# A two-layer graph network on one core: one-hots of four tiles in one f16 comparison, and raw weights in blocks of 256 KB

## The diff under test

- The 448 numbers of one tile (128 for the place, 320 for the key) are held four times, and every place and key is held as f16, once for each row of 64 numbers and twice side by side (`marks`). One `tensor_tensor` compares 4 x 448 = 1,792 numbers with the marks, which are broadcast over 32 pairs, and writes the one-hots of four tiles in tile order. Three buffers of 4 KB take the place of eight pairs. The f32 tables for the general way are made later, and most marks after tile 6.
- The raw weights come in blocks of 512 rows x 128 columns (256 KB, five buffers) instead of whole weights (two buffers), and leave in blocks of 256 KB (six buffers) instead of whole weights.
- `ih_n` and `ih_z` are no longer turned during the count. They are staged as they are, and TensorE transposes them in the gates: four blocks between the r products, four between the n products.
- `lo_part` of h and Wr0 is done five tiles after TensorE's part (three before), `u_lo` eight tiles after (four before). The biases are loaded after the last count.

```diff
+TB = 4
+NB = -(-FULL // TB)
+ROWS = (P + NT * AW) // 64
+HOT_BUF = [b % 2 if b < 6 else (b - 4) % 3 for b in range(NB)]
+SOON = 24
+RI = 5
+RO = 6
...
-TURNED = ["Wl1", "Wr1", "W1a", "W2", "hh_r", "ih_r", "ih_n", "hh_n", "ih_z", "hh_z"]
+TURNED = ["Wl1", "Wr1", "W1a", "W2", "hh_r", "ih_r", "hh_n", "hh_z"]
+LATER = ["Wl1", "Wr1", "W1a", "W2", "hh_r", "ih_r", "ih_n", "hh_n", "ih_z", "hh_z"]
...
-RAW_TILES = [15, 18, 21, 24, 26, 28, 32, 34, 36, 38, 40, 42, 44, 46]
-RAW_TILES += [48 + 11 * c + k for c in range(9) for k in (2, 5, 8)]
+RAW_TILES = [13, 16, 19, 21, 24, 26, 28, 32, 34, 38, 40, 44, 46] + [50 + 5 * c for c in range(20)]
...
+            def make_marks(a, b):
+                dve.tensor_copy(marks[:, a:b, 0:2 * PLACE_ROWS],
+                                places[:, a:b].unsqueeze(2).to_broadcast([P, b - a, 2 * PLACE_ROWS]))
+                link(dve.tensor_copy(marks[:, a:b, 2 * PLACE_ROWS:2 * ROWS],
+                                     keysA[:, a:b].unsqueeze(2).to_broadcast([P, b - a, 2 * (ROWS - PLACE_ROWS)])))
...
-            def tile_hots(t):
-                if t >= RB:
-                    dve.wait_ge(S["hot_used"], t - RB + 1)
-                dve.tensor_scalar(hot_b[t % RB][:, :], iota16[:, 0:P], placeF[:, t:t + 1], None, ALU.is_equal)
-                dve.tensor_scalar(hot_k[t % RB][:, :], iota16[:, :], keyA[:, t:t + 1], None, ALU.is_equal)\
-                   .then_inc(S["hot_ready"], 1)
+            def one_hots_of(b):
+                if HOT_FREE[b]:
+                    dve.wait_ge(S["hot_used"], HOT_FREE[b])
+                mark = marks[:, TB * b:TB * (b + 1), :].rearrange("p t (r e) -> p (t r) e", e=2).unsqueeze(2)
+                dve.tensor_tensor(hots[HOT_BUF[b]][:, :].rearrange("p (r i e) -> p r i e", i=32, e=2),
+                                  numbers[:, :, :].rearrange("p t (r i e) -> p (t r) i e", i=32, e=2),
+                                  mark.to_broadcast([P, TB * ROWS, 32, 2]), ALU.is_equal).then_inc(S["hot_ready"], 1)
...
             for t in range(FULL):
-                tile_hots(t)
+                if t % TB == 0:
+                    one_hots_of(t // TB)
+                if t == 2:
+                    general_tables()
+                if t == 6:
+                    make_marks(SOON, NB * TB)
...
-                pe.wait_ge(S["hot_ready"], t + 1)
-                pe.matmul(psG[g % 3], hot_b[t % RB][:, :], hot_k[t % RB][:, :], start=t == TRIPLE_OF[g][0],
+                pe.wait_ge(S["hot_ready"], t // TB + 1)
+                row = t % TB * ROWS * 64
+                hot = hots[HOT_BUF[t // TB]]
+                pe.matmul(psG[g % 3], hot[:, row:row + P], hot[:, row + P:row + ROWS * 64], start=t == TRIPLE_OF[g][0],
...
             for n in range(NT):
                 if n >= 2:
                     r_state(n)
+                if n < KC:
+                    job("ih_n", n)
                 product(bank[n % 2], nodes(RT, n), weights("ih_r"), start=False).then_inc(S["r_done"], 1)
...
                 product(bank[4 + n % 2], nodes(hT, n), weights("hh_n")).then_inc(S["n_done"], 1)
+                if n < KC:
+                    job("ih_z", n)
```

More of the change, by code:

```diff
@@ L51 @@
 TRIPLE_OF = [range(GA * g, min(GA * (g + 1), FULL)) for g in range(NA)]
-RB = 8
+TB = 4
+NB = -(-FULL // TB)
+ROWS = (P + NT * AW) // 64
+PLACE_ROWS = P // 64
+HOT_BUF = [b % 2 if b < 6 else (b - 4) % 3 for b in range(NB)]
+HOT_FREE = [max([TB * (c + 1) for c in range(b) if HOT_BUF[c] == HOT_BUF[b]], default=0) for b in range(NB)]
+SOON = 24
+RI = 5
+RO = 6
 GENERAL_AT = 20
@@ L68 @@
 JOBS += [("h2", n) for n in range(NT)]
+LN_CHUNKS = [(0, NT), (0, NT - 2), (NT - 2, NT)]
+JOBS += [("ih_n", k) for k in range(KC)]
+JOBS += [("ih_z", k) for k in range(KC)]
 JOB = {name: i for i, name in enumerate(JOBS)}
-LN_CHUNKS = [(0, NT), (0, NT - 2), (NT - 2, NT)]
-TURNED = ["Wl1", "Wr1", "W1a", "W2", "hh_r", "ih_r", "ih_n", "hh_n", "ih_z", "hh_z"]
+TURNED = ["Wl1", "Wr1", "W1a", "W2", "hh_r", "ih_r", "hh_n", "hh_z"]
+LATER = ["Wl1", "Wr1", "W1a", "W2", "hh_r", "ih_r", "ih_n", "hh_n", "ih_z", "hh_z"]
 BLOCKS = {w: KC for w in TURNED}
@@ L91 @@
 ADD_LAG = 2 * GA + 1
-STORED = [16 * (i // 2 + 1 + (i % 2 == 0 and i >= 2)) for i in range(len(TURNED))]
+LO_LAG = 5
 SLOT = {"Wl0": "A", "Wr0": "B", "Wl1": "A", "Wr1": "B", "W1a": "A", "W1b": "E", "W2": "B", "hh_r": "A",
@@ L155, in build_gnn @@
         W1b_lo = misc("W1b_lo", [P, D], f32r)
-        ring = Part(w1b_at, 4 * KB)
-        hot_b = [ring(f"hot_b{j}", [P, P], f16) for j in range(RB // 2)]
-        hot_k = [ring(f"hot_k{j}", [P, NT * AW], f16) for j in range(RB // 2)]
+        hots = [Part(w1b_at, 4 * KB)("hots0", [P, TB * ROWS * 64], f16)]
         W1b_done = Part(w1b_at, 4 * KB)
@@ L178, in build_gnn @@
         leaving = Part(slots.at + 16 * KB, 16 * KB)
-        outgoing = [leaving(f"outgoing{j}", [P, KC, D], f32) for j in range(2)]
+        outgoing = [leaving(f"outgoing{j}", [P, D], f32) for j in range(RO)]
         slot = {s: (slots(f"slot{s}_hi", [P, KC, D], f32r), slots(f"slot{s}_lo", [P, KC, D], f32r))
@@ L185, in build_gnn @@
         stage = stage_part("stage", [P, KC + 1, D], f32)
-        raw0 = Part(stage_at, 10 * KB)("raw0", [P, KC, D + ED], f32)
+        raw_part = Part(stage_at, 10 * KB)
+        raw = [raw_part(f"raw{j}", [P, KC, P], f32) for j in range(RI)]
         asum = [stage[:, KC, j * P:(j + 1) * P] for j in range(2)]
@@ L199, in build_gnn @@
         first_raw = early("first_raw", [P, KC, D], f32)
-        turned_w1b = early("turned_w1b", [P, D], f32)
         rows = Part(feat_at, 40 * KB)
@@ L260, in build_gnn @@
         va = [tmps(f"va{j}", [P, D], f32) for j in range(2)]
-        ring2 = Part(tmp_at, 4 * KB)
-        hot_b += [ring2(f"hot_b{j}", [P, P], f16) for j in range(RB // 2, RB)]
-        hot_k += [ring2(f"hot_k{j}", [P, NT * AW], f16) for j in range(RB // 2, RB)]
+        hots.append(Part(tmp_at, 4 * KB)("hots1", [P, TB * ROWS * 64], f16))
         ht_at = tmps.at
@@ L268, in build_gnn @@
         keyed = Part(za_at, 4 * KB)
-        iota16 = keyed("iota16", [P, NT * AW], f16)
+        hots.append(Part(za_at, 4 * KB)("hots2", [P, TB * ROWS * 64], f16))
         placeF = keyed("placeF", [P, TC], f32)
         keyF = keyed("keyF", [P, TC], f32)
-        keyA = keyed("keyA", [P, NA * GA], f32)
         from_w = keyed("from_w", [P, NWA], f32)
@@ L283, in build_gnn @@
         bias_at = bias.at
-        raw = [raw0, Part(bias_at, 10 * KB)("raw1", [P, KC, D + ED], f32)]
+        one_hots = Part(bias_at, 10 * KB)
+        numbers = one_hots("numbers", [P, TB, ROWS * 64], f16)
+        marks = one_hots("marks", [P, NB * TB, 2 * ROWS], f16)
+        places = one_hots("places", [P, NB * TB], f16)
+        keysA = one_hots("keysA", [P, NB * TB], f16)
         bl0_b = bias("bl0_b", [P, D], f32)
@@ L303, in build_gnn @@
             tab_ready tab2_ready hot_ready hot_used a_added one_ready one_used one_step one_added one_all
-            asum_made cnt_done cnt_out wl0_loaded wr0_loaded raw_pe raw_out split_hi split_lo ln_stats ln_sqrt ln_ready
+            asum_made cnt_done cnt_out wl0_loaded raw_pe raw_out split_hi split_lo ln_stats ln_sqrt ln_ready
             h_made staged tr_pe tr_hi tr_lo u_done u_out sv_done z_made g_made x1_made
@@ L315, in build_gnn @@
         p_gathered = [ctx.enter_context(nc.semaphore(f"s_p_gathered{j}")) for j in range(GB)]
-        raw_loaded = [ctx.enter_context(nc.semaphore(f"s_raw_loaded{j}")) for j in range(2)]
-        raw_stored = [ctx.enter_context(nc.semaphore(f"s_raw_stored{j}")) for j in range(2)]
+        raw_loaded = [ctx.enter_context(nc.semaphore(f"s_raw_loaded{j}")) for j in range(RI)]
+        raw_stored = [ctx.enter_context(nc.semaphore(f"s_raw_stored{j}")) for j in range(RO)]
         x_again = [ctx.enter_context(nc.semaphore(f"s_x_again{j}")) for j in range(2)]
@@ L354, in _, with load_raw @@
             sp.dma_start(real_i[FULL - P:FULL - P + 1, :], dst[E - P:E].unsqueeze(0)).then_inc(S["idx_loaded"], 16)
[L356 to L367, removed]
+            def load_raw(m):
+                if m >= RI:
+                    sp.wait_ge(S["raw_pe"], m - RI + 1)
+                w, k = (TURNED[RAW[m][0]], RAW[m][1]) if m < len(RAW) else ("Wr0", m - len(RAW))
+                sp.dma_start(raw[m % RI][:, :, :],
+                             weight_rows[w][:, k * P:(k + 1) * P].rearrange("(b p) k -> p b k", p=P))\
+                  .then_inc(raw_loaded[m % RI], 16)
@@ L369, in stage_weights, with store_turned @@
+            def store_turned(m):
+                i, k = RAW[m]
+                sp.wait_ge(S["raw_out"], m + 1)
+                sp.dma_start(turned[i, :, k, :], outgoing[m % RO][:, :]).then_inc(raw_stored[m % RO], 16)
             def stage_weights(w):
-                i = TURNED.index(w)
-                if i:
-                    sp.wait_ge(S["split_lo"], FIRST_RAW[w])
-                else:
-                    sp.wait_ge(S["tr_pe"], JOB[("Wr0", KC - 1)] + 1)
```

(95 more changed lines are left out.)

## The program it belongs to

```python
def sage_conv(x, src, dst, Wl, bl, Wr):
    summed = segment_sum(x[src], dst, N)
    cnt = segment_sum(ones, dst, N)
    mean = summed / maximum(cnt, 1.0)[:, None]
    return mean @ Wl.T + bl + x @ Wr.T

h = relu(layernorm(x))
x = x + relu(sage_conv(relu(sage_conv(h, Wl0, bl0, Wr0)), Wl1, bl1, Wr1))
h = relu(layernorm(x))
m = relu(concat([h[src], edge_attr]) @ W1.T + b1) @ W2.T + b2
agg = segment_sum(m, dst, N)
i_r, i_z, i_n = split(agg @ W_ih.T + b_ih, 3)
h_r, h_z, h_n = split(h @ W_hh.T + b_hh, 3)
r, z = sigmoid(i_r + h_r), sigmoid(i_z + h_z)
h_new = (1 - z) * tanh(i_n + r * h_n) + z * h
out = x + h + gamma * (h_new - run_mean) * rsqrt(run_var + 1e-5) + beta
```

## Baseline

| | |
|---|---|
| median of 3 (lowest, highest) | 796.76 us (796.56, 797.15) |
| profiled execution | 796.74 us, its span 794.8 us |
| granted TensorE clock, mean | 0.98 |
| TensorE busy | 735.4 us, 93% |
| VectorE busy | 576.7 us, 73% |
| ScalarE busy | 354.1 us, 45% |
| GpSimd busy | 222.2 us, 28% |
| bytes moved by DMA | 114.19 MB |

### Profiler output for the unedited kernel

The page is one execution under the profiler, slowest core; times in us unless marked ns, Lnnn a source line. Parts: engine busy times, 40 slices in busy tenths (PEclk is TensorE's granted clock), DMA queues, the critical chain, the costliest instruction groups (busy, mean ns, idle before and its releaser), DMA issues.

```text
span 794.8 us, 10433 instructions
## 1 busy us (share of the span) xinstructions
PE 735.4 (93%) x3461; PEld 585.0 (74%) x3461; DVE 576.7 (73%) x1064; ACT 354.1 (45%) x669; POOL 222.2 (28%) x222
## 2 busy tenths in 40 slices
PE   4579997999999998978999999999999899999996
PEld 2356664888888887866777777777768688788785
DVE  6789998575643445777999999999974451433898
ACT  8684331111231001526888888888862330212110
POOL 1000000000000001437777777777500000355232
PEclk9899998999999999998999999999999899999999
DMA  7177875010011120787888878888802010110343
GB/s 248 50 233 231 281 247 161 1 54 1 1 67 41 40 94 17 231 305 235 256 260 262 261 240 257 253 242 245 268 2 88 20 53 1 54 53 27 96 146 126
DMA packets 58950, 114.19 MB, mean 144 GB/s; under 512 B 5812, under 2 KB 27560, under 8 KB 56334
## 3 DMA queue, kind: packets, MB, share of 16 engines
q1 hardware_dynamic: 39838, 59.32, 23.4%
q0 software_dynamic: 13360, 43.79, 17.7%
q10 hardware_dynamic: 5696, 10.37, 3.7%
HBM read 92.28 MB, written 21.17 MB: 143 GB/s over the span
## 4 chain that ended last, share of the span: by engine, by line
PE 60%; issue 11%; DVE 7%; DMA 3%; POOL 1%; ACT 1%; POOLq 0%; SPq 0%; DVEq 0%; ACTq 0%
PE ps L1323 22%; PE ps L1462 5%; PE ps L1475 5%; PE ps L1476 5%; PE ps L1464 5%; PE ps L1463 5%; PE ps L1545 3%; PE ps L1417 3%; PE ps L1416 3%; PE ps L1451 2%; DMA p_table<-va 2%; DMA te<-h_stash 1%; PE ps L1484 1%; DVE tb L1260 1%; PE ps L1305 1%
## 5 line engine op out<-in xcount | busy, mean ns | idle before, releaser
L484 POOL DMA_INDIRECT gathered<-p_table,srcI x167 | 158.0, 946 | 65.6 <-issue 48.5
L471 POOL TENSOR_TENSOR xt<-x,h 128x512 f32<-128x512 f32 x10 | 13.3, 1338 | 327.9 <-ACT h L634 327.9
L1061 DVE TENSOR_TENSOR ps<-ps,gathered 128x1024 f32<-128x1024 f32 x84 | 101.9, 1213 | 3.9 <-DMA gathered<-p_table,srcI 3.9
L1069 DVE SCALAR_TENSOR_TENSOR m_lo<-ps,m_hi 128x1024 fp32r<-128x1024 f32 x84 | 100.6, 1198 | 0.0
L654 ACT ACTIVATE m_hi<-ps 128x1024 fp32r<-128x1024 f32 x84 | 85.4, 1017 | 10.1 <-DVE ps L1061 8.8
L1416 PE MATMUL ps<-u_hi,AT 128*128 128x512 f32 x200 | 77.9, 389 | 0.0
L1417 PE MATMUL ps<-u_lo,AT 128*128 128x512 f32 x200 | 77.8, 389 | 0.0
L1462 PE MATMUL ps<-W1b_hi,eaT_hi 128*128 128x512 f32 x167 | 73.6, 441 | 2.7 <-DVE m_lo L1069 2.0
L1475 PE MATMUL ps<-m_hi,hot 128*128 128x512 f32 x167 | 66.0, 395 | 0.8 <-DVE m_lo L1069 0.8
L1464 PE MATMUL ps<-W1b_hi,eaT_lo 128*128 128x512 f32 x167 | 66.5, 398 | 0.0
L1463 PE MATMUL ps<-W1b_lo,eaT_hi 128*128 128x512 f32 x167 | 66.4, 398 | 0.0
(11 more groups left out here) (254 smaller groups left out, 1629.4 us busy)
## 6 DMA issues: line engine op xcount, KB each, us to landing
ea<-in_edge_attr SPq DMA_DIRECT2D x41, 256.0 KB, 4.4
turned<-outgoing SPq DMA_DIRECT2D x10, 1024.0 KB, 8.7
stage<-turned SPq DMA_DIRECT2D x9, 1024.0 KB, 4.9
raw<-in_L_gnn_W_hh SPq DMA_DIRECT2D x3, 1024.0 KB, 6.4
raw<-in_L_gnn_W_ih SPq DMA_DIRECT2D x3, 1024.0 KB, 6.8
gathered<-p_table,srcI POOLq DMA_INDIRECT x167, 4.2
h_stash<-h ACTq DMA_DIRECT2D x10, 256.0 KB, 4.5
p_table<-va ACTq DMA_DIRECT2D x10, 256.0 KB, 3.3
```

The costliest lines, as they stand in the source:

```text
L484: pool.indirect_dma_start(out=gathered[b][:, j * D:(j + 1) * D], out_offset=None, in_=p_table[:, :], in_offset=bass.IndirectOffsetOnAxis(a ...
L1061: dve.tensor_tensor(psQ[n % QB][:, 0:k], psQ[n % QB][:, 0:k], gathered[n % GB][:, 0:k], ALU.add)\
L1069: dve.scalar_tensor_tensor(m_lo[n % MB][:, 0:w], psQ[n % QB][:, 0:w], 0.0, m_hi[n % MB][:, 0:w].bitcast(f32), ALU.max, ALU.subtract).then_ ...
```

## Timing with the edit

New time over old: 0.9858, so faster.

The kernel takes 785.88 us (784.76 to 787.96) against 796.95 us in the same comparison: a ratio of 0.9858, with a 95% interval from 0.9828 to 0.9887. The profiled execution took 786.26 us, its span is 784.4 us (794.8 before). The mean granted TensorE clock was 0.978 in it and 0.980 before, so the clock is not what made the kernel faster.

The account below looks back on a forecast made before the run. The prediction took VectorE and TensorE to run neck and neck in the counting stage, with TensorE setting the pace after the change. Its terms summed as 796.8 - 12.5 + 4.5 = 788.8 us, predicted as 789 us, range 780 to 798 us.

Parts of the forecast that it names:

- The comparison's price: Counting stage, VectorE: one comparison of 1,792 f16 elements for four tiles takes 1.0 us, against 1.48 us for eight small ones.
- at the f32 rate: Counting stage: the pair-broadcast comparison takes 1.9 us, 42 add 17 us on VectorE, kernel near 815 us; chance of slower 0.17.
- Who sets the pace afterwards: Counting stage after the change: VectorE has room, and TensorE sets the pace.
- The count's gain: Counting stage, TensorE: 9 us of 16.8 us of waits recovered, 3.5 us of transposes removed, together 12.5 us.
- the long one: Start of the counting stage: TensorE's 4.8 us wait for one-hots stays, as marks are now copied there too.
- The gates' price: Gates: TensorE turns 32 squares of two weights, 3.5 us, plus about 1 us of staging buffer waits; 4.5 us lost.
- The blocks: Weight loads: fewer bytes and 512-byte rows counted as nothing.
- The sum: Whole kernel: 796.8 us less 12.5 us in the count plus 4.5 us in the gates gives 788.8 us.

## Afterwards

### Why the kernel got faster, and where the forecast was off

**Main cause.** The time for one-hots on VectorE. The kernel before was held by VectorE in the counting stage: eight small comparisons took 1.48 us for four tiles, and VectorE was busy 19.99 of 20 us. One comparison of 1,792 f16 elements takes 1.03 us from start to start. With the old comparisons put back alone (and the lags of VectorE's other work that go with them), and all else of the change kept, the kernel took 797.24 us, against 785.88 us with the new one and 796.46 us before the change: the gain stands or falls with the comparison. The lags were not tried apart; VectorE was busy 20.00 of 20 us in that run (60 to 80 us), so that it had no room for another order of its work to use.

**The comparison's price** was taken as 1.0 us, an estimate between a two-tensor f32 row and a one-tensor f16 row. It was right (1.03 us from start to start, 1.083 us in the record), with some luck: 1.0 us was chosen between far bounds and not worked out from a row. What it hung on was also named: at the f32 rate it would take 1.9 us (a figure for which the forecast showed no working) and the kernel would end near 815 us. With each mark read with step zero along 64 numbers, instead of as a pair of equal f16 neighbours, it did take 2.018 us, and the kernel 818.14 us. So the doubled marks are what makes the change a gain. The Trainium skill, "Vector Engine (DVE) Microarchitecture Reference", §5.1, lets a two-tensor operation give two results a cycle if all operands are of two bytes, with step 1 or -1 and more than one element in the innermost dimension; both runs agree, 1,083 ns with pairs and 2,018 ns with step zero.

**Who sets the pace afterwards.** The forecast said TensorE. That holds: TensorE is busy 20.00 of 20 us and VectorE 18.86. With the two moved weights turned in the count again, eight more blocks of squares, the first product with AT started 5.9 us later (129.2 us against 123.3 us); with the old comparisons the same eight blocks, with their loads, copies and stores, did not move it later (134.9 with them, 135.1 us without). The same transposes cost nothing beside a full VectorE and cost time beside a full TensorE. Of the 5.9 us, 3.5 us are the transposes' own price, eight blocks at 0.44 us. Another 2.3 us are not TensorE's pace but one wait: ScalarE stood 3.41 us until the store of a block turned late had landed, and TensorE waited for what ScalarE was to split next.

**The count's gain: the term that was mis-sized.** The forecast recovered 9 us of the 16.8 us that TensorE was seen to wait for one-hots, and added 3.5 us for the transposes taken away: 12.5 us. Measured were 14.9 us at the first product with AT, so that 11.4 us stand where 9 us were put. Yet the waits for one-hots fell only from 16.8 to 11.3 us, by 5.5 us; the long one stayed, as forecast (4.8 us before, 4.7 us after). So the view of waits was the wrong base. A matmul's record is longer than the distance at which the next can start: the transposes of one block are recorded as 0.60 us and the next work starts after 0.43 us. In the kernel before such records covered idle TensorE: it showed as 19.17 of 20 us busy, yet ran 114 instructions there, and 122 after. The pace of equal work tells it: the 108 tiles between the first and the last product with Wl0 took 65.6 us before and 54.4 us after, 11.2 us less, at a granted clock of 1.00 in both. In that stretch of the kernel before, the view shows only 4.9 us of waits, and none after the change:

```profile
PE ps L1343 <- DVE hot_k L893: 4.9, 9, 1.3
```

Seven blocks fewer are turned in the stretch, 3.1 us at 0.44 us each, and 11.2 - 4.9 - 3.1 leaves 3.2 us of idle time that the records hid, an estimate. The other 3.7 us of the 14.9 us lie before and behind the 108 tiles; with the 256 KB blocks alone, which the forecast counted as nothing, 3.3 us were already gained there.

The Trainium skill, "Perfetto Trace Analysis", section "Identifying the Most-Contended Engine", says that the busy share of matmuls is no good measure of how close a kernel is to the roofline, because they are pipelined. These runs agree that it misleads: TensorE was 96% busy, and yet the 108 tiles went from 65.6 to 59.9 us with all ten weights turned in the count, where TensorE had one block more to turn in that stretch.

**The gates' price.** Forecast 4.5 us: 3.5 us for 32 transposes and 1 us of waits. From the product with W2 to the end the profile shows 2.8 us more than before (204.8 against 202.0 us), and 4.2 us more than with all ten weights turned in the count (200.6 us). With the old comparisons the same move cost 3.7 us there (205.8 against 202.1 us). So the forecast was near, if somewhat high. The transposes are there at 0.44 us for four, and a wait of 1.9 us for the staging buffer is new; a wait of 1.7 us on VectorE is gone, so that waits add 0.2 us on balance, not 1 us. Between the count and the gates 1.7 us more passed; over the runs that stretch of unchanged work varies by more than that (454.6 to 457.0 us in the profiles), and nothing is read from it.

**The blocks.** The 256 KB blocks were counted as nothing. Alone they took 795.74 us against 796.46 us (ratio 0.9989, 0.9973 to 1.0006): in that profile the products with AT start 3.3 us earlier than before (134.9 against 138.2 us), but hardly anything of it is left at the end. They free the 10 KB in which the marks and numbers lie, and that is their use here.

**The sum.** Forecast 12.5 - 4.5 = 8 us, measured 11.1 us (796.95 to 785.88). Of the count's 14.9 us, the comparison gives 5.7 us with ten weights turned there (134.9 to 129.2 us, with the 2.3 us wait for the late store in it) and 11.8 us with eight (135.1 to 123.3 us): the move of the two weights moves the count only once VectorE has room, and even then the gates give back most of it (788.16 us without the move, 785.88 us with it, two intervals that overlap). Without the late store the move would save about 3.5 us in the count and cost 3.7 to 4.2 us in the gates, an estimate from these runs that no run tried: it may well be worth nothing. That the sum came near owes something to luck, since the 9 us were a chosen share of the waits and neither the hidden idle time nor the earlier start with the blocks was in it.

### What to carry to other kernels

Where one engine makes operands for another, look at the pace of equal work, not at the waits of the engine that is served: pipelined records hide its idle time. A broadcast operand with step zero can halve VectorE's 16-bit rate; hold each value twice and broadcast the pair, and check it by the duration of one instruction. Taking work off the second busiest engine was worth nothing here until the busiest one had been relieved, so try such changes together. And when one change of a set is taken back, look for waits that only its new place makes: a last block turned four tiles later cost 2.3 us.

### What was not expected of the hardware

The two forms of the comparison differ only in how the marks are read, in pairs of neighbours or with step zero along a row, and take 1,083 and 2,018 ns for 1,792 elements, almost a factor of two. And loads in 512-byte rows, 81,223 packets in all with the blocks alone against 58,950 before, cost nothing that can be measured in the whole time: 795.74 against 796.46 us.
